# Attention units regrouped: one exp over three 512-query score tiles, two PSUM buffers of three banks

### What does this kernel compute?

```python
qkv = jnp.einsum('bsd,ed->bse', x, qkv_w) + qkv_b            # 16 heads of 64
scores = jnp.einsum('bhqe,bhke->bhqk', q, k) * scale          # per head
attn = jax.nn.softmax(scores, axis=-1)
out = jnp.einsum('bhqk,bhke->bhqe', attn, v)
...
x = x + _layernorm(attn_proj(out)); x = x + _layernorm(ffn(_layernorm(x)))
```

### What does the change do?

A unit is one key tile for 512 queries; there are 2048, and three make a group. A group has three score matmuls into three banks (two buffers of three banks), one exp of 128x1536, and three value matmuls. TensorE's order is values(n), scores(n + 4); the exp of group n + 4 needs the values of group n (four exp buffers). A half has 64 units, so a border can fall inside a group; there scores(n + 4) are issued before the wait for VectorE's copy. The broadcast row of reciprocals shares its place with C8, and the row of fb2 is loaded into f2f. VectorE's copy waits for `t_av` or the new `t_on`. The diff, cut to the attention:

```diff
@@ buffers
-    Abuf = [nxt("Ab%d" % i, QS, BF16) for i in range(3)]
+    Abuf = [nxt("Ab%d" % i, 1536, BF16) for i in range(4)]
...
-    rb = nxt("rb", QS, F32)
+    rb = at("rb", QS, F32, TOP)
...
@@ -563,19 +562,27 @@
         block.tensor(pre_tensor)
 
 
-    sems("v_kone", "d_K0", "d_K1", "d_Q0", "d_Q1", "d_V0", "d_V1", "t_qk", "a_exp", "t_av",
+    sems("v_kone", "d_K0", "d_K1", "d_Q0", "d_Q1", "d_V0", "d_V1", "t_qk", "a_exp", "t_av", "t_on",
          "v_on", "d_dn", "v_rc", "d_rc", "d_rb", "v_na", "d_bc", "d_pw", "t_pt", "a_pt", "d_iw", "d_fbr", "d_wt",
          "g_zero", "d_f2l", "g_f2", "d_f2s")
+    NU = 2048
+    NGR = (NU + 2) // 3
+    def groups_to(u):
+        return (u + 2) // 3
 
     def load_head(e, h):
         bi, j, rows = h & 1, h // 2, (h % 2) * 64
         if h >= 2:
-            e.wait_ge(sem["t_qk"], 64 * (h - 1))
+            e.wait_ge(sem["t_qk"], groups_to(128 * (h - 1)))
         e.dma_start(out=KTa[bi][0:64, :], in_=s_kt[j, rows:rows + 64, :]).then_inc(sem["d_K%d" % bi], 16)
         e.dma_start(out=QTa[bi][0:64, :], in_=s_qt[j, rows:rows + 64, :]).then_inc(sem["d_Q%d" % bi], 16)
-        e.dma_start(out=QTa[bi][64:65, :], in_=C8[h:h + 1, :]).then_inc(sem["d_Q%d" % bi], 16)
+        e.dma_start(out=QTa[bi][64:65, :], in_=C8[64 + h:65 + h, :]).then_inc(sem["d_Q%d" % bi], 16)
         if h >= 2:
-            e.wait_ge(sem["t_av"], 64 * (h - 1))
+            e.wait_ge(sem["t_av"], groups_to(128 * (h - 1)))
         e.dma_start(out=Vb[bi].rearrange("p (a c) -> p a c", c=65), in_=s_v[:, :, h * 65:(h + 1) * 65],
                     allow_slow_non_contiguous=True).then_inc(sem["d_V%d" % bi], 16)
 
...
@@ -652,43 +658,49 @@
         g.wait_ge(sem["d_wt"], 16 * 34)
 
     def att_tensor(t):
-        def scores(m):
-            h, half, kt = m // 64, (m // 32) % 2, m % 32
-            bi, use = h & 1, h // 2 + 1
-            if m % 64 == 0:
-                t.wait_ge(sem["d_K%d" % bi], 16 * use)
-                t.wait_ge(sem["d_Q%d" % bi], 32 * use)
-            if m >= 3:
-                t.wait_ge(sem["a_exp"], m - 2)
-            for hf in range(2):
-                q0 = half * 1024 + hf * 512
-                mm = t.matmul(bank(2 * (m % 3) + hf), KTa[bi][0:65, kt * 128:(kt + 1) * 128],
+        def scores(n):
+            if n >= 2:
+                t.wait_ge(sem["a_exp"], n - 1)
+            for u in range(3 * n, min(3 * n + 3, NU)):
+                h, q0, kt = u // 128, (u // 64) % 2 * 1024 + u % 2 * 512, u // 2 % 32
+                bi, use = h & 1, h // 2 + 1
+                if u % 128 == 0:
+                    t.wait_ge(sem["d_K%d" % bi], 16 * use)
+                    t.wait_ge(sem["d_Q%d" % bi], 32 * use)
+                mm = t.matmul(bank(u % 6), KTa[bi][0:65, kt * 128:(kt + 1) * 128],
                               QTa[bi][0:65, q0:q0 + 512], start=True, stop=True)
             mm.then_inc(sem["t_qk"], 1)
 
-        def values(m):
-            h, n, kt = m // 64, m // 32, m % 32
-            bi, use = h & 1, h // 2 + 1
-            if m % 64 == 0:
-                t.wait_ge(sem["d_V%d" % bi], 16 * use)
-            if kt == 0 and n > 0:
-                t.wait_ge(sem["v_on"], n)
-            t.wait_ge(sem["a_exp"], m + 1)
-            Vbv = Vb[bi].rearrange("p (a c) -> p a c", c=65)
-            for hf in range(2):
-                mm = t.matmul(bank(6 + hf)[0:65, :], Vbv[:, kt, :], Abuf[m % 3][:, hf * 512:(hf + 1) * 512],
+        def values(n, ahead):
+            t.wait_ge(sem["a_exp"], n + 1)
+            for u in range(3 * n, min(3 * n + 3, NU)):
+                h, kt, hf = u // 128, u // 2 % 32, u % 2
+                bi, use = h & 1, h // 2 + 1
+                if u % 128 == 0:
+                    t.wait_ge(sem["d_V%d" % bi], 16 * use)
+                if u % 64 == 0 and u > 0:
+                    if ahead < NGR:
+                        scores(ahead)
+                    t.wait_ge(sem["v_on"], u // 64)
+                Vbv = Vb[bi].rearrange("p (a c) -> p a c", c=65)
+                mm = t.matmul(bank(6 + hf)[0:65, :], Vbv[:, kt, :], Abuf[n % 4][:, u % 3 * 512:u % 3 * 512 + 512],
                               start=kt == 0, stop=kt == 31)
-            mm.then_inc(sem["t_av"], 1)
+                if u % 3 == 2:
+                    mm.then_inc(sem["t_av"], 1)
+                elif u % 64 == 63:
+                    mm.then_inc(sem["t_on"], 1)
+            if all(u % 64 or u == 0 for u in range(3 * n, 3 * n + 3)) and ahead < NGR:
+                scores(ahead)
 
         scores(0)
         scores(1)
-        for m in range(1025):
-            if m + 2 < 1024:
-                scores(m + 2)
-            if m >= 1:
-                values(m - 1)
-
-        t.wait_ge(sem["a_exp"], 1024)
+        scores(2)
+        scores(3)
+        for n in range(NGR):
+            values(n, n + 4)
+        t.wait_ge(sem["a_exp"], NGR)
         t.wait_ge(sem["d_pw"], 128)
         for k in range(8):
             if k >= 4:
@@ -699,11 +711,12 @@
             mm.then_inc(sem["t_pt"], 1)
 
     def att_scalar(a):
-        for m in range(1024):
-            a.wait_ge(sem["t_qk"], m + 1)
-            if m >= 3:
-                a.wait_ge(sem["t_av"], m - 2)
-            a.activation(out=Abuf[m % 3], in_=bank(2 * (m % 3), 2), func=AF.Exp, scale=0.125) \
+        for n in range(NGR):
+            a.wait_ge(sem["t_qk"], n + 1)
+            if n >= 4:
+                a.wait_ge(sem["t_av"], n - 3)
+            w = 512 * min(3, NU - 3 * n)
+            a.activation(out=Abuf[n % 4][:, 0:w], in_=bank(3 * (n % 2), 3)[:, 0:w], func=AF.Exp, scale=0.125) \
                 .then_inc(sem["a_exp"], 1)
         for k in range(8):
             a.wait_ge(sem["t_pt"], k + 1)
@@ -717,7 +730,11 @@
         v.drain().then_inc(sem["v_kone"], 1)
         for n in range(32):
             h, half = n // 2, n % 2
-            v.wait_ge(sem["t_av"], 32 * n + 32)
+            if (n + 1) % 3 == 0:
+                v.wait_ge(sem["t_av"], 64 * (n + 1) // 3)
+            else:
+                v.wait_ge(sem["t_on"], n + 1 - (n + 1) // 3)
             if n > 0:
                 v.wait_ge(sem["v_na"], n)
             v.tensor_copy(Osb[0:65, :], bank(6, 2)[0:65, :]).then_inc(sem["v_on"], 1)
```

More of the change, by code:

```diff
@@ L151, in build_nc @@
     f2b = nxt("f2b", 1024, BF16)
-    fbrow = nxt("fbrow", 1024, F32)
     assert place[0] <= TOP, place[0]
@@ L496, in pre_vector @@
         v.wait_ge(sem["a_c8"], 1)
-        v.tensor_scalar(C8[0:16, :], nq2[0:16, :], -1.0, 480.0, ALU.mult, ALU.add)
+        v.tensor_scalar(C8[64:80, :], nq2[0:16, :], -1.0, 480.0, ALU.mult, ALU.add)
         v.wait_ge(sem["a_c8"], 2)
@@ L587, in att_sync @@
                     allow_slow_non_contiguous=True).then_inc(sem["d_iw"], 16)
-        e.dma_start(out=fbrow[0:1, :], in_=fb2.unsqueeze(0)).then_inc(sem["d_fbr"], 16)
+        e.dma_start(out=f2f[0:1, :], in_=fb2.unsqueeze(0)).then_inc(sem["d_fbr"], 16)
         e.dma_start(out=mubc, in_=mu.unsqueeze(0).broadcast_to([128, D]),
@@ L601, in att_sync @@
             if n < 16:
-                if n > 0:
-                    e.wait_ge(sem["g_f2"], n)
+                e.wait_ge(sem["g_f2"], n + 1)
                 e.dma_start(out=f2f, in_=fw2[n * 128:(n + 1) * 128, :]).then_inc(sem["d_f2l"], 16)
-                e.wait_ge(sem["g_f2"], n + 1)
+                e.wait_ge(sem["g_f2"], n + 2)
                 e.dma_start(out=s_fw2[n], in_=f2b).then_inc(sem["d_f2s"], 16)
@@ L645, in att_gpsimd @@
         g.wait_ge(sem["d_fbr"], 16)
-        g.tensor_tensor(fb2_r[0:1, :], fbrow[0:1, :], iwbc[0:1, :], ALU.mult)
+        g.tensor_tensor(fb2_r[0:1, :], f2f[0:1, :], iwbc[0:1, :], ALU.mult).then_inc(sem["g_f2"], 1)
         for k in range(16):
```

### What does the profiler show before the change?

The page is one execution under the profiler, slowest core; times in us unless marked ns, Lnnn a source line. Parts: engine busy times, 40 slices in busy tenths (PEclk is TensorE's granted clock), DMA queues, the critical chain, the costliest instruction groups (busy, mean ns, idle before and its releaser), DMA issues. The chain is left out here.

```text
span 2533.4 us, 37329 instructions; the slowest of 8 cores (2518.6 to 2533.4 us)
## 1 busy us (share of the span) xinstructions
PE 2185.5 (86%) x11344; PEld 1032.8 (41%) x11344; DVE 1044.5 (41%) x1445; ACT 1656.0 (65%) x2170; POOL 245.8 (10%) x316
## 2 busy tenths in 40 slices
PE   5999992799999999999999895779898898989875
PEld 3433440333333333333333343444546363645433
DVE  5433552010001000000000284596777869695871
ACT  1344221799999999999999645455565656555541
POOL 1200003110000000000000040000111111011112
PEclk9999996899999999999999997899899998989897
DMA  9953417932222232221110183022535443453546
GB/s 179 158 121 96 137 54 119 140 61 55 56 55 55 55 58 54 36 35 30 30 30 9 60 259 107 9 84 84 175 100 164 147 148 134 125 188 104 171 154 200
DMA packets 239902, 255.75 MB, mean 101 GB/s; under 512 B 145425, under 2 KB 159761, under 8 KB 237666
## 3 DMA queue, kind: packets, MB, share of 16 engines
q1 hardware_dynamic: 191522, 216.15, 31.3%
q0 software_dynamic: 48192, 37.21, 9.1%
HBM read 227.14 MB, written 50.59 MB: 110 GB/s over the span
## 5 line engine op out<-in xcount | busy, mean ns | idle before, releaser
L706 ACT ACTIVATE Ab<-pf 128x1024 bf16<-128x1024 f32 x1024 | 943.2, 1195 | 58.2 <-PE pf L679 57.2
L679 PE MATMUL pf<-Ab,Vb 128*65 128x512 bf16 x2048 | 610.7, 379 | 68.8 <-ACT Ab L706 36.7
L665 PE MATMUL pf<-QTa,KTa 65*128 65x512 bf16 x2048 | 609.4, 378 | 28.4 <-DMA QTa<-C 27.6
L679 PEld LDWEIGHTS pf<-Ab,Vb 128*65 128x65 bf16 x2048 | 223.1, 110 | 309.5 <-issue 86.7
L1199 ACT ACTIVATE T<-pf 128x512 f32<-128x512 f32 x480 | 259.8, 603 | 99.0 <-PE pf L1032 35.7
L723 DVE COPY Osb<-pf 65x1024 f32<-65x1024 f32 x32 | 39.1, 1220 | 660.4 <-PE pf L679 660.4
L665 PEld LDWEIGHTS pf<-QTa,KTa 65*128 65x128 bf16 x2048 | 146.5, 96 | 352.9 <-issue 313.8
L394 PE MATMUL pf<-XnT,wT 128*128 128x512 bf16 x768 | 181.7, 383 | 2.0 <-DVE wT L444 1.1
L1095 PE MATMUL pf<-ring,hrT 128*128 128x512 bf16 x512 | 142.3, 408 | 43.0 <-DMA ring<-s_fw 42.7
L1027 PE MATMUL pf<-CW,HL 128*128 128x512 bf16 x480 | 146.3, 417 | 21.7 <-ACT T L1199 21.0
L526 ACT ACTIVATE sqt<-Kst 128x512 bf16<-128x512 bf16 x64 | 40.3, 630 | 172.3 <-DVE Kst L469 172.0
(11 more groups left out here) (223 smaller groups left out, 2535.3 us busy)
## 6 DMA issues: line engine op xcount, KB each, us to landing
ring<-s_fw SPq DMA_DIRECT2D x384, 256.0 KB, 4.4
xt<-xb SPq DMA_DIRECT2D x32, 512.0 KB, 9.9
s_v<-Vst SPq DMA_DIRECT2D x8, 1040.0 KB, 5.9
Vb<-s_v SPq DMA_DIRECT2D x16, 520.0 KB, 10.5
s_kt<-Kst SPq DMA_DIRECT2D x8, 1024.0 KB, 4.2
KTa<-s_kt SPq DMA_DIRECT2D x16, 512.0 KB, 6.9
rb<-s_rc SPq DMA_DIRECT2D x32, 256.0 KB, 4.7
f2f<-fw SPq DMA_DIRECT2D x16, 512.0 KB, 8.8
```

The lines of the kernel that those rows point to most:

```text
L665: mm = t.matmul(bank(2 * (m % 3) + hf), KTa[bi][0:65, kt * 128:(kt + 1) * 128], QTa[bi][0:65, q0:q0 + 512], start=True, stop=True)
L679: mm = t.matmul(bank(6 + hf)[0:65, :], Vbv[:, kt, :], Abuf[m % 3][:, hf * 512:(hf + 1) * 512], start=kt == 0, stop=kt == 31)
L706: a.activation(out=Abuf[m % 3], in_=bank(2 * (m % 3), 2), func=AF.Exp, scale=0.125) \
```

### What were the times without the change?

| | before |
|---|---|
| time, median of 3 runs | 2541.25 us |
| the profiled execution's time | 2534.93 us |
| its span, slowest core | 2533.4 us (cores 2518.6 to 2533.4) |
| mean granted TensorE clock of the cores | 0.943 to 0.949 of full speed |

### What was predicted before the run?

ScalarE's exps were taken to bound the attention: 21.33 groups x 1.35 = 28.8 us plus a 1.1 us border make a half of 29.9 us, 0.3 less, over 32 halves 11 us. Forecast 2530 us, between 2510 and 2556.

### Did it help?

Faster: a run takes 1.1% less time than it did.

The changed kernel took 0.9888 of the time of before, 95% interval [0.9869, 0.9907]: 2511.2 to 2513.4 us against 2540.2 to 2542.0 us on the same chip, 28 us less. The likeliest case was forecast at 2530 us, 11 us less.

A forecast was written before the change was run, and what follows sets the result against it.

The forecast's parts named there:

- The likeliest case: Whole kernel: 2530 us, 11 us less over 32 halves; within 2% 0.87, faster by over 2% 0.05.
- ScalarE bounds the attention: Attention between borders: exp follows exp every 0.919 us, while TensorE could go faster, 0.217 us a matmul.
- an exp of 1536 costs 1.34 us: ScalarE's wider exp: 0.919 us plus 0.42 for a further 512 columns, some 1.34 us.
- three limits: Pace of a group: ScalarE 1.34, TensorE 1.30, two-buffer loop 1.32 us almost coincide, so 1.35 us was taken.
- the two-buffer loop: Between borders: exp 1.62, three scores 0.81 and two hand-overs of 0.1 us give 2.63 us for two groups.
- the way to the other side: Slower case: two-buffer hand-overs of 0.3 us pace groups at 1.51 us, 2642 us; slower by over 2% had chance 0.08.
- the 1.62 us: In the two-buffer loop: an exp of 1536 columns from start to end, 1.195 + 0.42 us.
- the size of the border: Where one half ends and the next begins: ScalarE still loses about 1.1 us, against 0.8 before.
- The sum: At a border: 1.81 us from last value slot to next values, 0.65 filled by scores issued first; ScalarE loses about 1.1.
- The mechanism given for the border: At a border: exp(n + 4) also needs the values behind the wait, so ScalarE still loses about 1.1 us.

### Why was the prediction right in kind and too small in size?

A half is the attention of 1024 queries of one head, 64 units; a border is where one half ends and VectorE copies its sums. All figures by the half are of core 0.

The main cause of the 28 us is ScalarE's own pace. The attention was bound by its exps before and is after; 683 exps of 1536 columns, one every 1.343 us, replace 1024 exps of 1024 columns, one every 0.917 us. The fixed cost of an exp is 0.063 us, from three widths (0.490, 0.917 and 1.343 us for 512, 1024 and 1536 columns), and 341 of them are 21 to 22 us. Another 5 us come from the borders between halves, 0.75 us each in place of 0.90 in the mean over all of them; 2 of these 5 come at the end of the last half alone. The last 1 to 2 us lie outside the halves and were not traced.

- That ScalarE bounds the attention, and that an exp of 1536 costs 1.34 us, was right. Only the pace was taken as 1.35 us a group, since three limits seemed to coincide (ScalarE 1.34, TensorE 1.30, the loop of exp and scores over two buffers 1.32). They don't add up: with the score matmuls cut to half their width the scores still started every 1.34 us, nearly all behind a wait for ScalarE. The 0.007 us a group that was too much makes 0.14 us a half, 4 us in all.
- That the two-buffer loop could set a slower pace, the way to the other side, did not happen. A lone exp of 1536 columns lasts 1.45 us, not the 1.62 us that I had from adding to 1.195 us; that mean was of exps that overlap their forerunner and so wait inside their own record.
- The step that failed is the size of the border, forecast at 1.1 us and measured at 0.75 (0.82 without the last, shorter half), which is 0.35 us in each of 32 halves, 11 us of the 17 between forecast and measurement. It had the sign wrong too: the border was to grow by 0.3 us and eat half of the gain in pace; it shrank by 0.15 us. The sum took the way from the last value slot to the next value matmul, 1.81 us, less 0.65 us for three scores. The same sum for the kernel before, with two scores in between, is 1.81 - 0.43 = 1.38 us, where its trace shows 0.76 us of idle time, so the rows at hand spoke against it. The delay was counted from the moment at which scores can first hand over to the exp. At one border of the trace the scores end at 518.49 us and could hand over at 518.6, but ScalarE is busy to 518.88 and, with exps overlapping by 0.11 us, due for the next one only at 518.77, so 0.2 us of the delay cost nothing; and the copy's way from the last value slot to the next value matmul was 1.70 us, not 1.81. At a third of the borders, those that fall between two groups, the idle time is only 0.35 us.
- The mechanism given for the border, that the exp four groups on needs the values behind the wait for the copy, is what ends the idle time, but isn't what holds it. With a fifth exp buffer the time stayed at 2511 to 2513 us and the stop moved by one exp, to where the scores come late in TensorE's order, 2.30 us behind the ones before. With three banks a buffer there are only two buffers: when a border's scores are in, ScalarE has one exp of 1.34 us still to do beside them, and the next scores are 2.31 us away.

What the prediction did not see is that the same amount was to be had the other way. With exps of 1024 columns as before, three PSUM buffers, a fourth exp buffer and the scores first at borders, the kernel took 0.9877 [0.9856, 0.9898] of the time of before: the pace stays at 0.917 us and 176 exps run without a stop. With three exp buffers in that kernel the half was 30.15 us, nearly the 30.24 us of before. And in the changed kernel with the copy's wait ahead of the scores, the time is 1.0056 [1.0007, 1.0105] of before: the border grows to 1.68 us and eats the whole gain. Of these 1.68 us, 0.36 are TensorE's lower clock: it waits up to 1.54 us for the copy, and behind 5 of 31 borders its granted clock was 0.50 for some microseconds, where the changed kernel shows no such fall. So the change has three effects: the wide exp takes 0.68 us from a half, having only two PSUM buffers keeps the border dear, and the scores first hold it at 0.75 us. Whether both gains can be had together was not tried.

### What carries over to other kernels?

Take an engine's cost per instruction as a line through two sizes, by the time from start to start where there is no gap; the mean length of overlapping records gives neither the pace nor the length of a lone one. For a periodic stop (here a copy every 30 us), compare the length of the gap in the feeding engine with the work that the bound engine has ready; more, smaller buffers can be worth as much as fewer, larger instructions, and both counts (PSUM and exp buffers) must reach over the gap. When an added buffer leaves the time as it was, look at what ends the idle time: if the releaser changed, a second wait of the same length stood behind the first. And when an edit costs more than the work that it moved, look at the granted clock behind the stop: here over a third of the added cost was that.

### What did the runs show of the hardware?

ScalarE's exp, from PSUM in float32 to SBUF in bf16 with 128 partitions, follows a line from 512 to 1536 columns, over one, two or three banks alike: 0.063 us and 0.834 ns a column from start to start. The Trainium skill, "ScalarE: Activation LUTs", section "What ACT_TABLE_LOAD costs", has 0.833 ns a column, which these runs bear out. It gives 186 ns fixed for an ACTIVATE with immediate scale and bias and an overlap of 93 ns back to back; as an estimate that leaves 93 ns an instruction, where the runs show 63.

TensorE at its full granted clock (1.00 in the stretch from 488 to 1400 us of the changed kernel) started a matmul of 512 columns every 0.216 us behind a border (16 in the 3.46 us from 519.12 to 522.58), with 128x65 and 65x128 weights in turn. Its score groups behind the border shown above started at 519.99, 521.28, 522.58, 523.89 and 525.23 us: the last step is 1.34 us, so within four groups it was back to waiting for ScalarE.

With the copy's wait ahead of the scores TensorE stood up to 1.54 us at a border, 1.32 in the mean. Behind 5 of 31 of these stops (core 0; 5 to 7 on the others) its granted clock fell from 1.00 to 0.50, that is from 2.4 to 1.2 GHz, for about 3 to 7 us; a matmul of 512 columns then started every 0.427 us. With stops of up to 1.17 us (the kernel before) and 0.63 us (the changed one) the granted clock over all halves reads 1.00. The stop before the fall need not be that long where TensorE has less to do: with half-width scores it waited 0.21 us in nearly every group and up to 0.9 us at a border, and the clock fell behind 2 of 31 borders of core 0.
